# V in two halves of the heads, single copies of x and attention, row scaling and routing weights on GpSimd

**Trace summary.** How to read it: one execution, slowest core, us unless ns; L and a number is a source line. 1 busy time by engine, 2 the same in 40 slices (tenths; PEclk the granted TensorE clock), 3 DMA queues, 4 the chain that set the end, 5 groups by cost and what they waited for, 6 DMA issues and landing times.

```text
span 302.0 us, 5349 instructions
## 1 busy us (share of the span) xinstructions
PE 258.4 (86%) x1880; PEld 206.3 (68%) x1882; DVE 174.4 (58%) x525; ACT 126.8 (42%) x333; POOL 120.4 (40%) x130
## 2 busy tenths in 40 slices
PE   6797899798879998887359899999999999999920
PEld 2665677576657777555224489898989899999920
DVE  6544455776786876585792344747383838382310
ACT  0233456646727576354050341717171717260400
POOL 7233103233344645403745002727263635454370
PEclk9999789979979999899659999999999999999995
DMA  7931699930001021101202994918172736331331
GB/s 233 300 138 39 149 219 225 191 68 2 2 26 33 29 81 40 37 10 55 70 28 58 249 232 108 232 42 202 52 189 88 154 89 154 64 39 12 37 37 12
DMA packets 26538, 30.40 MB, mean 101 GB/s; under 512 B 3182, under 2 KB 22866, under 8 KB 26513
## 3 DMA queue, kind: packets, MB, share of 16 engines
q1 hardware_dynamic: 19232, 24.01, 30.1%
q0 software_dynamic: 5760, 5.39, 10.7%
q10 hardware_dynamic: 1520, 0.67, 0.9%
HBM read 19.71 MB, written 10.11 MB: 99 GB/s over the span
## 4 chain that ended last, share of the span: by engine, by line
PE 69%; issue 7%; DVE 6%; POOL 6%; DMA 5%; ACT 4%; SPq 1%; POOLq 0%; DVEq 0%; ACTq 0%
PE bank L616 14%; PE scores L438 6%; PE scores L607 5%; PE scores L608 5%; PE scores L601 5%; PE scores L604 5%; PE scores L600 5%; PE bank L461 4%; PE bank L416 3%; DMA early<-in_patches 3%; POOL slots L1132 3%; PE bank L392 2%; PE bank L393 2%; PE scores L445 2%; PE bank L585 2%
## 5 line engine op out<-in xcount | busy, mean ns | idle before, releaser
L1171 POOL DMA_INDIRECT out_rows<-blank,tok x32 | 55.5, 1733 | 76.4 <-DVE blank L1059 69.4
L789 ACT ACTIVATE blank<-scores 128x480 f32<-128x480 f32 x32 | 18.3, 572 | 63.3 <-PE scores L608 63.3
L616 PE MATMUL bank<-w_sb,blank 128*120 128x192 f32 x256 | 42.9, 326 | 0.0
L616 PEld LDWEIGHTS bank<-w_sb,blank 128*120 128x120 f32 x256 | 41.4, 183 | 0.1
L1073 DVE TENSOR_TENSOR blank<-blank,scores 128x480 f32<-128x480 f32 x32 | 20.9, 654 | 30.6 <-ACT blank L789 30.6
L1132 POOL DMA_INDIRECT slots<-rows,slot x24 | 25.8, 1074 | 20.5 <-DVE rows L966 15.1
L692 ACT COPY vbd<-bank 48x96 f32<-48x96 f32 x64 | 15.2, 238 | 40.8 <-PE bank L416 39.6
L600 PE MATMUL scores<-z0h,wah 128*128 128x480 f32 x64 | 25.3, 395 | 0.4 <-ACT z0h L758 0.4
L607 PE MATMUL scores<-z,wbh 128*128 128x480 f32 x64 | 24.2, 378 | 0.3 <-DVE z L1055 0.3
L601 PE MATMUL scores<-z0h,wal 128*128 128x480 f32 x64 | 24.4, 382 | 0.0
L604 PE MATMUL scores<-z0l,wah 128*128 128x480 f32 x64 | 24.4, 381 | 0.0
(11 more groups left out here) (148 smaller groups left out, 517.9 us busy)
## 6 DMA issues: line engine op xcount, KB each, us to landing
early<-in_w SPq DMA_DIRECT2D x8, 512.0 KB, 4.8
early<-in_w SPq DMA_DIRECT2D x16, 256.0 KB, 6.5
w_sb<-in_w SPq DMA_DIRECT2D x8, 384.0 KB, 3.4
slots<-blank SPq DMA_DIRECT2D x1, 3045.0 KB, 18.8
keys<-slots SPq DMA_DIRECT2D x8, 380.6 KB, 8.4
early<-in_patches SPq DMA_DIRECT2D x4, 384.0 KB, 8.7
h_all<-in_hinit SPq DMA_DIRECT2D x1, 864.0 KB, 6.9
early<-in_tokw SPq DMA_DIRECT2D x1, 576.0 KB, 6.4
```

Of the source, the lines that this page charges most:

```text
L616: mm = pe.matmul(o, hT[:, m, c * CR:(c + 1) * CR], w2_sb[:, par, m, :], start=(m == 0), stop=(m == MH - 1))
L1171: pool.indirect_dma_start(out=out, out_offset=bass.IndirectOffsetOnAxis(ap=tok[:, e, c:c + 1], axis=0), in_=yw[:, c, :], in_offset=None, b ...
```

**Starting point.**

- Time, median of 3 runs: 302.86 us (301.74 to 305.04)
- The profiled execution: 304.01 us, span 302.0 us
- Granted PE clock, mean: 0.934
- PE busy: 258.4 us, 86%
- DVE busy: 174.4 us, 58%
- ACT busy: 126.8 us, 42%
- POOL busy: 120.4 us, 40%
- Chain that ended last: PE 69%, issue 7%, DVE 6%, POOL 6%, DMA 5%, ACT 4%

**Task.**

```python
h = patches @ W + b + pos_emb; h = concatenate([h, txt], axis=1)
n = layernorm(h)
q, k = rope(n @ Wq + bq), rope(n @ Wk + bk); v = n @ Wv + bv
h = h + softmax(causal(q k^T / 4)) v @ Wo + bo          # 12 heads
x = layernorm(h)
top_p, top_i = top_k(softmax(x @ gate_w.T), 2); w = top_p / sum(top_p)
buf[expert, place] = x                                   # place < 480
z = 2 buf * rsqrt(mean((2 buf)^2) + 1e-6) * norm_w
y = buf + (silu(z @ w1) * (z @ w3)) @ w2
h = h + sum over the two experts of w * y
```

**Modification.** It does five things. The v product of each image is made in two halves of the heads, each half put on the partitions at which `vbd` wants it, so that two copies of 192 columns replace four of 96. `xT0`/`xT1` and `oT0`/`oT1` become one buffer each, filled by one copy in place of two; their bias row is the transpose of a column of ones. GpSimd's power gives the standard deviation of the first norm and the RMS factor directly. The scaling of the rows of the second norm moves from VectorE to GpSimd. The routing weights move from VectorE to GpSimd too, with a power of -1 in place of the reciprocal. A row is one number shorter, and the residual rows are written out after the residual in place of after the scaling.

```diff
 def v_product(j):                                  # TensorE
-    for x, w, first in ((xT0, wv0_sb, True), (xT1, wv1_sb, False)):
-        for two in range(2):
-            mm = pe.matmul(v_o[two * HALF:two * HALF + S, :], x[:, g, lo + two * S:lo + (two + 1) * S],
-                           w[:, :], start=first, stop=not first)
+    for two in range(2):
+        for n, w in enumerate((wv0_sb, wv1_sb)):
+            for odd in range(2):
+                mm = pe.matmul(v_o[odd * HALF:odd * HALF + S, two * D // 2:(two + 1) * D // 2],
+                               xT[0:(P, D1 + 1)[n], n, g, lo + two * S:lo + (two + 1) * S],
+                               w[:, odd * D // 2:(odd + 1) * D // 2], start=(n == 0), stop=(n == 1))
     mm.then_inc(s_vp, 1)
...
 def copy_x(t):                                     # ScalarE
-    act.copy(xT0[:, g, lo:lo + P], x_o[0])
-    act.copy(xT1[0:D1, g, lo:lo + P], x_o[1][0:D1, :]).then_inc(s_xT, 1)
+    act.copy(xT[:, :, g, lo:lo + P], b5[:, 0:2 * P].rearrange("p (n k) -> p n k", n=2)).then_inc(s_xT, 1)
...
 def copy_v(j):
-    for two in range(2):
-        for odd in range(2):
-            row, lo = two * HALF, odd * HALF
-            act.copy(vbd[lo:lo + S, j % 2, two, :, odd, 0:HD],
-                     v_o[row:row + S, :].rearrange("p (a b d) -> p a b d", b=2, d=HD)[:, :, odd, :]).then_inc(s_v, 1)
+    for odd in range(2):
+        lo = odd * HALF
+        act.copy(vbd[lo:lo + S, j % 2, :, :, odd, 0:HD],
+                 v_o[lo:lo + S, :].rearrange("p (a b d) -> p a b d", a=2, d=HD)).then_inc(s_v, 1)
...
 def copy_attention(j):
-    for o, rows_, n in ((oT0, P, 0), (oT1, D1, 1)):
-        ins = act.copy(o[0:rows_, g, lo:lo + 2 * S].rearrange("p (a b) -> p a b", a=2),
-                       attn_o[n][0:rows_, :].rearrange("p (a b) -> p a b", a=2)[:, :, 0:S])
-    ins.then_inc(s_oT, 1)
+    act.copy(oT[:, :, g, lo:lo + 2 * S].rearrange("p n (a b) -> p n a b", a=2),
+             b7[:, 0:2 * P].rearrange("p (n a b) -> p n a b", n=2, a=2)[:, :, :, 0:S]).then_inc(s_oT, 1)
...
 def residual(t):                                   # VectorE
-    link(dve.bn_aggr(mv2[:, :], st2[:, :]))
     if t >= 2:
-        dve.wait_ge(s_pw, t - 1)
-    link(dve.tensor_scalar(vp[:, t % 2, 0:1], mv2[:, 1:2], LN_EPS, None, ALU.add))
-    link(dve.reciprocal(iv[:, :], vp[:, t % 2, 0:1]))
-    dve.tensor_scalar(vp[:, t % 2, 1:2], iv[:, :], mv2[:, 1:2], RMS_EPS / 4, ALU.mult, ALU.add).then_inc(s_vp2, 1)
+        dve.wait_ge(s_row, t - 1)
+    link(dve.bn_aggr(mv2[:, t % 2, :], st2[:, :]))
+    dve.scalar_tensor_tensor(vp[:, t % 2, :], small_sb[:, ONE0:ONE0 + 3], mv2[:, t % 2, 1:2],
+                             small_sb[:, EPS0:EPS0 + 3], ALU.mult, ALU.add).then_inc(s_vp2, 1)
...
-def norm2(t):
+def pick(t):
     dve.wait_ge(s_top, t + 1)
     dve.max_index(choice[:, t, :], top[:, t, :], lg[:, t, :]).then_inc(s_choice, 1)
-    dve.wait_ge(s_pw, t + 1)
-    dve.tensor_scalar(rows[:, t, 0:D], h_all[:, t, :], mv2[:, 0:1], rows[:, t, RSTD_COL:RSTD_COL + 1],
-                      ALU.subtract, ALU.mult).then_inc(s_row, 1)
...
 def assign(b, bank):
-    dve.tensor_tensor(slot[:, 2 * lo:2 * hi], over[:, 0:2 * n], base[:, 0:2 * n], ALU.add)
-    dve.wait_ge(s_ratio, b + 1)
-    link(dve.tensor_scalar(total[:, 0:n], ratio[:, 0:n], 1.0, None, ALU.add))
-    link(dve.reciprocal(wts[:, 0:n, 0], total[:, 0:n]))
-    link(dve.tensor_tensor(wts[:, 0:n, 1], wts[:, 0:n, 0], ratio[:, 0:n], ALU.mult))
-    link(dve.tensor_tensor(wk[:, 0:n, :, :], hot[:, 0:n, :, :],
-                           wts[:, 0:n, :].unsqueeze(3).to_broadcast([P, n, 2, E]), ALU.mult))
-    dve.tensor_tensor(rows[:, lo:hi, W_COL:W_COL + E], wk[:, 0:n, 0, :], wk[:, 0:n, 1, :],
-                      ALU.add).then_inc(s_slot, 1)
+    dve.tensor_tensor(slot[:, 2 * lo:2 * hi], over[:, 0:2 * n], base[:, 0:2 * n], ALU.add).then_inc(s_slot, 1)
...
 def power2(t):                                     # GpSimd
     pool.wait_ge(s_vp2, t + 1)
-    pool.tensor_tensor(rows[:, t, RSTD_COL:RSTD_COL + 2], vp[:, t % 2, :], small_sb[:, POW0:POW0 + 2],
+    pool.tensor_tensor(dev2[:, t, :], vp[:, t % 2, :], small_sb[:, POW0 + GT - 2:POW0 + GT + 1],
                        ALU.pow).then_inc(s_pw, 1)
+    pool.wait_ge(s_pw, t + 1)
+    pool.tensor_tensor(rows[:, t, RMS_COL:RMS_COL + 1], dev2[:, t, 1:2], dev2[:, t, 2:3], ALU.mult)
+    pool.tensor_scalar(rows[:, t, 0:D], h_all[:, t, :], mv2[:, t % 2, 0:1], dev2[:, t, 0:1],
+                       ALU.subtract, ALU.mult).then_inc(s_row, 1)
+
+def weights(b):
+    pool.wait_ge(s_hots, b + 1)
+    pool.wait_ge(s_ratio, b + 1)
+    pool.tensor_scalar(total, ratio, 1.0, ...)       # five steps, each waits for the one before
+    pool.tensor_tensor(wts[:, 0:n, 0], total, -1, ALU.pow)
+    pool.tensor_tensor(wts[:, 0:n, 1], wts[:, 0:n, 0], ratio, ALU.mult)
+    pool.tensor_tensor(wk, hot, wts, ALU.mult)
+    pool.tensor_tensor(rows[:, lo:hi, W_COL:W_COL + E], wk[:, 0:n, 0, :], wk[:, 0:n, 1, :],
+                       ALU.add).then_inc(s_weights, 1)
 
 def scatter(t):
     pool.wait_ge(s_slot, ...)
+    pool.wait_ge(s_weights, ...)
     pool.wait_ge(s_row, t + 1)
...
     if j in MULTIPLIED:
         rotated(MULTIPLIED[j])
+    if j in ROUTED:
+        weights(ROUTED[j])
 scatter(8)
 power2(11)
-for t in SCATTERED[NPAIR + 2]:                      # 9, 10, 11
-    scatter(t)
+weights(3)
+scatter(9)
+scatter(10)
+weights(4)
+scatter(11)
```

More of the change, by code:

```diff
@@ L39 @@
 CC, CR = 4, CAP // 4
-ROW = D + E + 3
-W_COL, ID_COL, RSTD_COL, RMS_COL = D, D + E, D + E + 1, D + E + 2
+ROW = D + E + 2
+W_COL, ID_COL, RMS_COL = D, D + E, D + E + 1
 FAR = 1.0e5
@@ L49 @@
 VCOLS = np.concatenate([np.arange(h * HD, (h + 1) * HD) for h in ORDER])
+EVEN_ODD = np.concatenate([np.arange(h * HD, (h + 1) * HD) for h in ORDER[0::2] + ORDER[1::2]])
 MULTIPLIED = {0: 2, 2: 3, 3: 4, 4: 5, 5: 6, 6: 7, 7: 8, 9: 9, 10: 10, 11: 11}
@@ L57 @@
 ROUTED = {7: 0, 11: 1, 15: 2}
-SCATTERED = {8: (0,), 9: (1,), 10: (2,), 12: (3,), 13: (4,), 14: (5,), 16: (6,), 17: (7,), 18: (9, 10, 11)}
+SCATTERED = {8: (0,), 9: (1,), 10: (2,), 12: (3,), 13: (4,), 14: (5,), 16: (6,), 17: (7,)}
 BATCHES = [(0, 1, 2), (3, 4, 5), (6, 7, 8), (9, 10), (11,)]
 EXP0, POW0 = 0, E
-IDS0 = POW0 + 3
+ONE0, EPS0 = POW0 + 2 * GT, POW0 + 2 * GT + 3
+NEG0 = EPS0 + 3
+IDS0 = NEG0 + GT
 SPARE0 = IDS0 + NT
@@ L85, in shape_constants @@
     experts = np.tile(np.arange(E, dtype=np.float32), (P, 1))
-    power = np.full((P, 3), -0.5, np.float32)
+    small = RMS_EPS / 4
+    line = [-0.5] * GT + [0.5] * GT + [1.0, 1.0 + small, 1.0] + [LN_EPS, small * LN_EPS, LN_EPS] + [-1.0] * GT
+    power = np.tile(np.array(line, np.float32), (P, 1))
     ids = (np.arange(NT)[None, :] * P + np.arange(P)[:, None]).astype(np.float32)
@@ L167, in build @@
         mv = sb("mv", [P, NT, 2])
-        ve1 = sb("ve1", [P, NT])
-        rstd1 = sb("rstd1", [P, NT])
-        std1 = sb("std1", [P, NT])
+        dev1 = sb("dev1", [P, 2, NT])
+        ve1 = sb("ve1", [P, 2, NT])
         xn = sb("xn", [P, 2, 2 * P])
-        xT0 = sb("xT0", [P, 2, GTOK])
-        xT1 = sb("xT1", [D1 + 1, 2, GTOK])
+        xT = sb("xT", [P, 2, 2, GTOK])
         rc = sb("rc", [P, 2 * D])
@@ L185, in build @@
         att = sb("att", [P, 2 * P])
-        oT0 = sb("oT0", [P, 2, GTOK])
-        oT1 = sb("oT1", [D1 + 1, 2, GTOK])
+        oT = sb("oT", [P, 2, 2, GTOK])
         st2 = sb("st2", [P, 6])
-        mv2 = sb("mv2", [P, 2])
-        vp = sb("vp", [P, 2, 2])
-        iv = sb("iv", [P, 1])
+        mv2 = sb("mv2", [P, 2, 2])
+        vp = sb("vp", [P, 2, 3])
+        dev2 = sb("dev2", [P, NT, 3])
         rows = sb("rows", [P, NT, ROW])
@@ L276, in build @@
         sR = sem("vector_step_R"); s_hots = sem("hots_ready"); s_pos = sem("positions"); s_posr = sem("positions_read")
-        s_gap = sem("logit_gap"); s_ratio = sem("ratio_ready"); s_slot = sem("slot_ready")
+        s_gap = sem("logit_gap"); s_ratio = sem("ratio_ready"); s_slot = sem("slot_ready"); s_share = sem("share_step"); s_weights = sem("weights_ready")
         s_disp = sem("slots_written"); s_cleared = sem("slots_cleared")
@@ L349, in residual @@
             def residual(lo, hi):
-                sp.wait_ge(s_row, hi)
+                sp.wait_ge(s_res, hi)
                 sp.dma_start(ho[:, lo:hi, :], h_all[:, lo:hi, :]).then_inc(s_h_out, 16)
@@ L391, in qk_product @@
                 g, lo = (t // GT) % 2, (t % GT) * P
-                pe.matmul(qk_o, xT0[:, g, lo:lo + P], wqkg0_sb[:, :], start=True, stop=False)
-                pe.matmul(qk_o, xT1[:, g, lo:lo + P], wqkg1_sb[:, :], start=False, stop=True).then_inc(s_qkp, 1)
+                pe.matmul(qk_o, xT[:, 0, g, lo:lo + P], wqkg0_sb[:, :], start=True, stop=False)
+                pe.matmul(qk_o, xT[0:D1 + 1, 1, g, lo:lo + P], wqkg1_sb[:, :], start=False, stop=True).then_inc(s_qkp, 1)
             def turn_qk(t):
@@ L411, in v_product @@
                 if j >= 1:
-                    pe.wait_ge(s_v, 4 * j)
+                    pe.wait_ge(s_v, 2 * j)
```

(67 more changed lines are left out.)

**Predicted.** TensorE, waiting only for ScalarE's late copies, was taken to bound the kernel to about 137 us, then GpSimd's scatters up to the experts. 302.9 - 5 + 4 gave about 302 us; predicted 301.6, range 297 to 306.5.

**Effect.** The edit cost 0.91% of the run time.

Over 20 runs each the changed kernel takes 304.18 us (301.72 to 308.1) and the kernel before 301.84 us (299.35 to 305.33). The ratio is 1.0091, 95% interval 1.0067 to 1.0114: the change makes the kernel 0.9% slower, some 2.7 us.

The account below looks back on a forecast made before the run.

Parts of the forecast that it names:

- The end of the scatter: GpSimd's list before the experts: scaling 3 us plus weights 4.4, less the filled gap 3.2, about 4 us later.
- the old idle time of 3.19 us: GpSimd's idle time before the scatter of tile 9, forecast to be filled by the moved work, 3.2 us off the cost.
- The row scaling: On GpSimd at the end: with a small product and a wait about 1 us for each of tiles 9 to 11, 3 us.
- The two sets of weights: Batches 3 and 4 on GpSimd before scatters: five dependent steps, about 2.2 us each, 4.4 us more.
- The attention loop: Up to about 137 us, bound by TensorE waiting for ScalarE's late copies: all terms together 5 us less.
- the wait for the attention copy: TensorE before each projection, about 0.44 us; with one copy about 0.2 less, over 12 tiles 2.5 us.
- the lighter VectorE list: In the attention loop, together with the start: an estimated 1.5 us less.
- The copies into the operand of the values: A pair's vbd copies: two at 300 ns for four at 238, 0.35 us less; late iterations gain about 1 us.
- The strongest way to the other side: GpSimd's small dependent steps take much longer, the tail grows by 7 us, copies are off the path: 307 us.
- a further gain that no term carried: VectorE relieved in the attention loop may let the gain be some 3 us larger.

**Why the prediction was wrong.**

The prediction was 301.6 us, a gain of 1.3 us on the 302.86 us then known; measured was a loss of 2.7 us (ratio 1.0091). The main cause of the loss is the routing weights on GpSimd. With them alone given back to VectorE the kernel took 298.62 us, 0.9845 of the kernel before, where the full change took 303.97 us, 1.0104, on the same chip. GpSimd computes two sets of weights between the last scatters, in an in-order list that the experts wait for: 2.76 us for the first and 2.60 us for the second, from the first step to the next scatter.

The end of the scatter, foretold 4 us more: this is the step that failed. The distance from the first scatter of tile 6 to the last scatter grew by 6.4 us, 21.35 to 27.76. The mechanism was as foretold, the old idle time of 3.19 us filled included; three terms were too small. The row scaling was priced by GpSimd's two-operand add of the same width, 590 ns, and takes 1014; with its product and waits a tile's step on GpSimd grew from 0.76 us (the power alone) to 2.2, 1.4 us where 1.0 was taken. For three tiles that is 3.8 us in place of 3, as some idle time was filled. The two sets of weights were priced at 4.4 us and added 5.1, as 0.84 us of issue stand between each and the next scatter, where a scatter behind another waits 0.30. And the transfers from tile 9 on take 0.7 us more, which no term had: two of them 2.01 and 1.96 us where two took 1.48 and 1.96. Together 3.8 + 5.1 + 0.7 - 3.2 is the 6.4.

The attention loop, foretold 5 us less, gained by a size that is known only roughly, and not by the terms that were named. The stretch from the last pair's scores to the first expert took 37.1 us before and 43.4 after; the kernel as a whole grew by 2.7, so about 3.5 us were gained ahead of it. The second measurement of the changed kernel gives 3.1 by the same sum. With both moves to GpSimd undone that stretch was 38.5 us and the kernel 3.35 us faster (ratio 0.9889), which leaves 4.7 us; the other variants give 5.4 to 6.6. One of them, with more idle products on TensorE, has the same loop as the changed kernel, and gives 5.4, so such a sum is good to some 2 us.

The largest term of those 5 us was the wait for the attention copy, 0.44 us before each projection, to shrink by 0.2 at each of twelve: 2.5 us. It shrank by 0.06 in eight of them, from 3.5 us to 3.0 in all. And 2.6 of the 3.5 us stood before the last three projections, behind the last pair's scores, where GpSimd's scatters set the pace; the nine projections ahead of that waited 0.9 us in all, and 0.8 after the change. One copy of 128 x 192 takes 321 ns where two took 244 and 234. Nor did TensorE wait only for ScalarE in the loop: its largest wait for another engine was 2.9 us for VectorE, and that one fell to 1.1. This points to the lighter VectorE list, for which 1.5 us were estimated, but no run separates it from the copies. As far as the total came near 5 us, that was luck. The copies into the operand of the values took 320 ns for two estimated at 300.

The warm-up of TensorE was left out. Before, its idle products ran without a gap to within 0.6 us of the rows for expert 0. Now the first set ends 4.6 us before the last scatter has landed, and behind that gap 19 of the 20 products that follow take 312 ns each; in a variant without the gap they take 226. They end after the rows have come. From the start of the last scatter to expert 0 it is 8.18 us where it was 7.58. With enough products to leave no gap it was 7.74, and the kernel took 302.75 us, by ratio the time before, 1.0000 (0.9958 to 1.0043). The traces show 0.8 us of that gain, 0.4 here and 0.4 in the scatters; the other 2 us are open, so the low clock may have a larger part in the loss than the traces give it.

The row scaling was counted as 3 us of cost and the weights as 4.4, with the gap set against both. The two are not alike. With the weights on VectorE, scaling on GpSimd gives 22.27 us of scatters and scaling on VectorE 22.78. With the scaling on VectorE, that engine waits 1.52 us for GpSimd's power before it scales tile 11, the weights of tiles 9 and 10 are done at 149.50 us, and GpSimd waits 2.97 us for them. With the scaling on GpSimd it fills that time, and VectorE, free of the wait, has the weights at 146.19, before GpSimd has scaled the rows. The weights on GpSimd come after the scaling, with no idle time left to fill. Once the full change is there, taking only the scaling away shortens the scatters by 0.8 us, and taking only the weights away by 5.5.

The strongest way to the other side had been named, a tail longer by 7 us with the copies off the path, 307 us. Its first half came: from the first scatter of tile 6 to expert 0 it was 7.0 us more. Of its second half, the wait for the attention copy hardly moved, yet the loop as a whole gained. The final number, besides, lay 0.3 us below its own sum, 301.9, for a further gain that no term carried.

The Trainium skill (GPSIMD Engine Reference, the introduction) calls GpSimd the wrong choice for ordinary elementwise arithmetic, with VectorE roughly 2x faster. This case agrees in direction: 1014 ns against 374, a factor of 2.7, for the row scaling. Yet with the weights on VectorE the scaling on GpSimd cost nothing that could be measured: the kernel took 0.9845 of the time before with it and 0.9889 (0.9822 to 0.9956) without it.

**What to carry to other kernels.**

Before work is moved to an engine because its busy share is low (GpSimd had 40%), look at the stretch in which that engine's own list is what the rest waits for; there moved work that finds no idle time is paid in full, and the same work can stay moved elsewhere. With only three scalings and two sets of weights given back, and all the rest of the change kept, the kernel took 297.17 us, 0.9827 of the time before, in place of 1.0091. An idle gap pays for the work that can be done in it, not for the work behind it; so order the added pieces by when their inputs come, and price them with a row of the same operation, and not only of the same width. Before a wait is counted as gain, look in which stretch it stands: one that stands where another engine sets the pace returns little.

**What the runs showed of the hardware.**

- GpSimd, 128 x 192 in f32: adding two operands takes 590 ns, subtracting and multiplying by two numbers per partition from one operand 1014.
- GpSimd's power of 1, 2, 3 and 6 numbers a partition takes 0.58, 0.72 to 0.78, 0.9 and 1.34 us; a product of one or two takes 0.19.
- A scatter by GpSimd begins 0.84 us after the last of the weights' steps, 0.18 us after a row scaling and 0.61 after the product of one number alone. Why was not tried.
- ScalarE's copies from PSUM grow less than their width: 48 x 96 takes 238 ns, 48 x 192 takes 320; 128 x 96 takes 244, 128 x 192 takes 321.
- The v product in 16 passes of 96 columns in place of 8 of 192 takes TensorE nearly as long: 0.84 to 0.88 us in the timeline at the full clock against 0.82 to 0.86.
